# Two and four PSUM banks for the attention's rings, the first expert's pick matrices made by two engines, and matrix products that nobody reads

## What was changed

In the attention the score ring gets two banks (0 and 1) and the back ring four (2 to 5). In both expert layers VectorE makes the first expert's pick matrices of the last two batches straight from `slots`, while GpSimd makes those of the first two; the first four gathers go in the order 0, 2, 1, 3. GpSimd's loop is written out, and its two semaphore steps for the empty places fall away. TensorE gets three runs of products that nobody reads (`idle_products`, 512 columns of bf16 into a bank that is free): 16 at the start of the layer, 22 from three rounds before the end of the selection, 12 behind the transposes of the slots. The title under which the change came also names a scan; the diff has no line of it.

```diff
+    def idle_products(self, pe, count, bank):
+        for _ in range(count):
+            pe.matmul(self.bank[bank][:], self.ident16[:], bcast(self.ident16[:, 0:1], (0, 4), (1, P)), start=True, stop=True)
...
-    RING1, RING2, NPT, NSLOT = 3, 3, 8, 3
+    RING1, RING2, NPT, NSLOT = 2, 4, 8, 3
...
-                act.activation(probT[:, u % NPT, :], k.bank[3 + u % RING2][:], ACT.Exp).then_inc(exped, 1)
+                act.activation(probT[:, u % NPT, :], k.bank[RING1 + u % RING2][:], ACT.Exp).then_inc(exped, 1)
...
+    SHARED = 2
+    NEAR = CAP // 8 - 3
...
-            with pool.Fori(0, E // 2) as i:
-                for s in range(2):
-                    pool.wait_ge(pick_used, i * 2 + s + 1)
-                    pool.tensor_copy(own[:, s, :], slots[:, bass.ds(i * 2 + s, 1), :].rearrange("p e j -> p (e j)")).then_inc(own_ready, 1)
...
+            for e in range(E):
+                s = e % 2
+                if e >= 2:
+                    pool.wait_ge(pick_used, e - 1)
+                pool.tensor_copy(own[:, s, :], slots[:, e, :]).then_inc(own_ready, 1)
+                pool.wait_ge(own_ready, e + 1)
+                for n in range(SHARED if e == 0 else B):
+                    for j in range(n * TPB, (n + 1) * TPB):
+                        last = pool.tensor_scalar(pick[:, s, j, :], number[:], own[:, s, j:j + 1], None, ALU.is_equal)
+                    last.then_inc(pick_ready, 1)
...
             for r in range(CAP // 8):
+                if r == NEAR:
+                    dve.sem_inc(slots_near, 1)
...
+            dve.wait_ge(slots_ready, 1)
+            for n in range(SHARED, B):
+                for j in range(n * TPB, (n + 1) * TPB):
+                    last = dve.tensor_scalar(pick[:, 0, j, :], number[:], slots[:, 0, j:j + 1], None, ALU.is_equal)
+                last.then_inc(pick_by_dve, 1)
...
         def _(pe):
+            k.idle_products(pe, 16, 7)
             norm.tensor(pe)
...
+            pe.wait_ge(slots_near, 1)
+            k.idle_products(pe, 22, 1)
             pe.wait_ge(slot_ready, 1)
...
             last.then_inc(slot_turned, 1)
+            k.idle_products(pe, 12, 1)
             pe.wait_ge(slots_ready, 1)
...
-            for n in range(B):
-                gather(0, 0, n)
+            for n in (0, 2, 1, 3):
+                gather(0, 0, n, True)
+            pe.wait_ge(pick_by_dve, B - SHARED)
```

More of the change, by code:

```diff
@@ L533, in score_back @@
                         pe.wait_ge(exped, u - RING2 + 1)
-                    pe.matmul(k.bank[3 + u % RING2][:], qkT[rows, n % NSLOT, hp, 1, c * P:(c + 1) * P], qmT[rows, n % 2, hp, :], start=True, stop=True)
+                    pe.matmul(k.bank[RING1 + u % RING2][:], qkT[rows, n % NSLOT, hp, 1, c * P:(c + 1) * P], qmT[rows, n % 2, hp, :], start=True, stop=True)
                 for e in range(2):
@@ L538, in score_back @@
                         w = w0 + i * CG
-                        last = pe.matmul(k.bank[3 + u % RING2][i * CG:(i + 1) * CG, :], spread[:], bias_parts[:, n // B % 2, 2 * hp + e, w:w + T],
+                        last = pe.matmul(k.bank[RING1 + u % RING2][i * CG:(i + 1) * CG, :], spread[:], bias_parts[:, n // B % 2, 2 * hp + e, w:w + T],
                                          start=False, stop=True, skip_group_check=True, tile_position=(0, i * CG))
@@ L638, in layer_moe_experts @@
         part_made, part_taken = sem("part_made"), sem("part_taken")
-        own_ready, own_seen, pick_ready, pick_used = sem("own_ready"), sem("own_seen"), sem("pick_ready"), sem("pick_used")
+        own_ready, pick_ready, pick_by_dve, pick_used = sem("own_ready"), sem("pick_ready"), sem("pick_by_dve"), sem("pick_used")
+        slots_near = sem("slots_near")
         xin_ready, xin_copied, h_ready, gelu_done = sem("xin_ready"), sem("xin_copied"), sem("h_ready"), sem("gelu_done")
@@ L662, in _ @@
             pool.wait_ge(number_made, 2)
-            pool.sem_inc(pick_used, 2)
             for i in range(2):
@@ L667, in _ @@
             pool.wait_ge(slots_ready, 1)
-            with pool.Fori(0, E // 2) as i:
-                for s in range(2):
-                    pool.wait_ge(pick_used, i * 2 + s + 1)
-                    pool.tensor_copy(own[:, s, :], slots[:, bass.ds(i * 2 + s, 1), :].rearrange("p e j -> p (e j)")).then_inc(own_ready, 1)
-                    pool.wait_ge(own_ready, i * 2 + s + 1)
-                    pool.sem_inc(own_seen, 1)
-                    for n in range(B):
-                        for j in range(n * TPB, (n + 1) * TPB):
-                            last = pool.tensor_scalar(pick[:, s, j, :], number[:], own[:, s, j:j + 1], None, ALU.is_equal)
-                        last.then_inc(pick_ready, 1)
+            for e in range(E):
[8 more added lines that the diff above has]
+                    last.then_inc(pick_ready, 1)
         @block.scalar
@@ L779, in _, with gather @@
             last.then_inc(slot_turned, 1)
+            k.idle_products(pe, 12, 1)
             pe.wait_ge(slots_ready, 1)
-            def gather(e, s, n):
-                pe.wait_ge(pick_ready, e * B + n + 1)
+            def gather(e, s, n, first=False):
+                if first and n >= SHARED:
+                    pe.wait_ge(pick_by_dve, n - SHARED + 1)
+                else:
+                    pe.wait_ge(pick_ready, n + 1 if first else e * B + n + 1 - (B - SHARED))
                 for j in range(TPB):
```

## The program it belongs to

```python
x = x + _L0_attn_a_ref(_layernorm(x), ...)   # attention, 16 heads of 8, bias from the relative position
x = x + _L0_ffn_ref(_layernorm(x), ...)      # 8 experts, each takes the tokens that score highest for it
x = x + _L0_attn_b_ref(_layernorm(x), ...)
x = x + _L0_ffn_ref(_layernorm(x), ...)
...
# attention
scores = jnp.einsum('bhtd,bhsd->bhts', q, k) / np.sqrt(D_HEAD)
scores = scores + _rpe_bias(T, w1, b1, w2, b2)[None]
out = jnp.einsum('bhts,bhsd->bhtd', jax.nn.softmax(scores, axis=-1), v)
# experts: k = 2 * 512 / 8 = 128 tokens of each batch for each expert
probs = jax.nn.softmax(jnp.einsum('ntd,ed->nte', x, gate_w), axis=-1)
g, m = jax.lax.top_k(probs.transpose(0, 2, 1), k)
xin = x[batch_idx, m]
h = jnp.einsum('nekf,efd->nekd', gelu(jnp.einsum('nekd,edf->nekf', xin, w1)), w2)
out = zeros.at[batch_idx, m].add(g[..., None] * h)
```

## Where the time went without the edit

| | |
|---|---|
| runs shown | 1843.44, 1840.86, 1844.87 us |
| median | 1843.44 us |
| the profiled execution's own time | 1840.44 us |
| its span | 1838.7 us |
| TensorE | busy 1435.4 us (78%), 9138 products |
| VectorE | 1223.6 us (67%) |
| GpSimd | 759.3 us (41%) |
| ScalarE | 730.5 us (40%) |
| attention, from its first work to the end of its block | about 7 to 361 us of the span |
| first expert layer | about 361 to 543 us |
| second expert layer | about 606 to 788 us |

### One profiled run, no edit

How to read it: one execution, slowest core, us unless ns; L and a number is a source line. 1 busy time by engine, 2 the same in 40 slices (tenths; PEclk the granted TensorE clock), 3 DMA queues, 4 the chain that set the end, 5 groups by cost and what they waited for, 6 DMA issues and landing times. The chain is left out here.

```text
span 1838.7 us, 26374 instructions
## 1 busy us (share of the span) xinstructions
PE 1435.4 (78%) x9138; PEld 950.7 (52%) x9138; DVE 1223.6 (67%) x2818; ACT 730.5 (40%) x1218; POOL 759.3 (41%) x944
## 2 busy tenths in 40 slices
PE   3899999728976259974898895699994685569997
PEld 2323222227864248832665664577762484447775
DVE  6766666363565745576998997766658636776665
ACT  2376666521113212156543441444444211244443
POOL 3821211027611166302565664455552230545555
PEclk9699999958999569987999997799997697579999
DMA  2210100000110001000000002100000000210000
GB/s 74 68 52 19 58 2 1 24 1 24 34 22 1 24 12 35 23 17 1 1 1 1 1 1 60 30 1 1 1 1 6 1 1 1 60 30 1 1 1 23
DMA packets 39332, 32.70 MB, mean 18 GB/s; under 512 B 13856, under 2 KB 33392, under 8 KB 39216
## 3 DMA queue, kind: packets, MB, share of 16 engines
q1 hardware_dynamic: 39216, 31.21, 6.2%
HBM read 29.99 MB, written 1.21 MB: 17 GB/s over the span
## 5 line engine op out<-in xcount | busy, mean ns | idle before, releaser
L429 DVE CUSTOM_DVE_ANT_1 la_neg<-bank,la_table 128x512 f32<-128x512 f32 x256 | 165.8, 688 | 63.2 <-PE bank L520 63.2
L1690 DVE SCALAR_TENSOR_TENSOR xn<-xn,bank 128x512 f32<-128x512 f32 x144 | 99.0, 687 | 140.1 <-PE bank L1705 138.6
L1340 PEld LDWEIGHTS bank<-le_diag,le_dtxT 128*128 128x128 f32 x1024 | 126.5, 191 | 80.5 <-issue 59.0
L1340 PE MATMUL bank<-le_diag,le_dtxT 128*128 128x128 f32 x1024 | 142.0, 282 | 25.4 <-DVE le_h L1258 21.2
L1258 DVE TENSOR_TENSOR_SCAN le_h<-le_keep,bank 128x512 f32<-128x512 f32 x128 | 155.2, 1213 | 3.8 <-PE bank L1340 3.8
L1589 ACT ACTIVATE xn<-bank 128x512 f32<-128x512 f32 x144 | 86.1, 598 | 167.4 <-PE bank L1705 166.9
L356 ACT ACTIVATE la_probT<-bank 128x512 f32<-128x512 f32 x256 | 139.1, 598 | 25.9 <-PE bank L539 23.9
L1548 POOL TENSOR_TENSOR lf_h_low<-lf_wu,lf_h_high 128x512 fp32r<-128x512 f32 x84 | 109.3, 1301 | 90.5 <-ACT lf_h_high L1574 90.5
L1548 POOL TENSOR_TENSOR lh_h_low<-lh_wu,lh_h_high 128x512 fp32r<-128x512 f32 x84 | 109.3, 1301 | 90.3 <-ACT lh_h_high L1574 90.3
L1196 ACT ACTIVATE le_keep<-le_dt,le_A 128x512 f32<-128x512 f32 x128 | 92.2, 722 | 133.0 <-DVE le_h L1258 133.0
L1111 POOL TENSOR_TENSOR le_hc<-le_hc 128x512 f32<-128x512 f32 x64 | 81.0, 1266 | 101.4 <-DVE le_hc L1267 97.6
(11 more groups left out here) (599 smaller groups left out, 3698.9 us busy)
## 6 DMA issues: line engine op xcount, KB each, us to landing
la_table<-la_scratch SPq DMA_DIRECT2D x4, 1792.0 KB, 6.6
la_bias_parts<-la_scratch_parts SPq DMA_DIRECT2D x12, 248.0 KB, 5.8
lb_w1s<-in_L_ffn_w_dram SPq DMA_DIRECT2D x8, 256.0 KB, 2.7
lb_w2s<-in_L_ffn_w_dram SPq DMA_DIRECT2D x8, 256.0 KB, 3.1
ld_w1s<-in_L_ffn_w_dram SPq DMA_DIRECT2D x8, 256.0 KB, 2.7
ld_w2s<-in_L_ffn_w_dram SPq DMA_DIRECT2D x8, 256.0 KB, 3.1
out_dram<-x SPq DMA_DIRECT2D x1, 1024.0 KB, 5.1
le_win<-in_L_attn_a_w_in_dram SPq DMA_DIRECT2D x1, 256.0 KB, 2.7
```

What stands on the lines that cost most here:

```text
L429: dve.tensor_tensor_reduce(out=neg[:, u % 2, :].rearrange("p (c i) -> p c i", i=P), in0=k.bank[u % RING1][:].rearrange("p (c i) -> p c i", ...
L1340: last = pe.matmul(k.bank[4 + q % 2][:, j * P:(j + 1) * P], dtxT[:, (g * G2 + bb) * TPB + j, c, :], diag[:, d % DIAGS, j, :], start=True, ...
L1690: dve.scalar_tensor_tensor(gated[:, n % 2, :], sl, 1.0 if t < ET else ALPHA, up, ALU.mult, ALU.mult).then_inc(gated_ready, 1)
```

## On the chip

Run time went down by 1.8%.

The changed kernel takes **1808.49 us** (median of four runs, 1807.05 to 1810.92) against 1842.72 for the kernel before on the same chip: a ratio of **0.9815**, 95% interval 0.9803 to 0.9827, so 34.2 us faster. The forecast was 1814.5. The profiled executions, 1840.44 and 1810.92 us, lie 29.5 apart, their spans 31.3; the first is 2.3 under its kernel's median and the second 2.4 above, so the profiles show less than the medians do. The spans can be cut at five places that both programs have.

What follows compares the result with a forecast made beforehand. TensorE's order of work was taken to set the pace in mid-attention. Attention 16.0 + 2.3 - 1.0 = 17.3 us plus two expert layers at 5.8, 11.6, made 28.9 saved: 1814.5 us, range 1800 to 1835.

Steps and rivals of the forecast that it cites:

- Back ring: Attention: with four banks a pair's second score product no longer waits for an exponential; 1.46 us gained per group of eight steps.
- the last 0.32: Attention, per group: a milder pair wait not gained, since the mix behind it starts only after ScalarE's copy of the mix.
- the end: Attention behind the last scores: some eleven back steps, five with a 0.57 loss, 2.9 us; taken as 2.3.
- Score ring: Attention: with two banks the second score product waits for VectorE's reduction; 0.27 us in one short odd step, 0.05 in another, per group.
- Head of the attention, 1.0: Attention head, TensorE at half clock: two score banks cost 0.22 us per two of 24 products, 2.6 at most; 1.0 booked.
- Picks, 3.5 a layer: Expert layers: first picks shared by VectorE and GpSimd make the last gathers end sooner; 3.5 us saved a layer.
- The fear that VectorE would be held to GpSimd's pace: Expert layers: strictly alternating picks cut the saving to 1.2 or 2.6 us; rival with clock down, 1826, chance 0.12.
- First expert's clock, 1.0 a layer: First expert's first products, 2.07 us where full clock gives half: unread products save 0 to about 2, 1.0 a layer taken.
- Small products, 1.3 a layer: L770 in the expert layers, 6.97 us at 0.50 clock: unread products save 0 to 3.3, 1.3 a layer taken.
- the sign that was to prove me wrong: Slots waiting for unread products in the expert layers: slot transposes 2.1 us late if all twenty-two run at the low level.

## Afterwards

### Why the prediction was right, and where its parts were wrong

- **Back ring.** Right in mechanism and size: pair products no longer split, 1.95 for the even step, 16.39 for the group, and the last 0.32 kept back by ScalarE's copy of the mix. The last three distances between copies of the mix fell from 16.66, 14.07 and 9.94 to 16.38, 12.41 and 8.95: 2.9 for the end, 2.3 forecast. The other twelve fell from 17.57 to 16.38, 1.19 each, forecast 1.14; the prediction's 17.47 was a little short because its stretch takes in shorter steps at its ends. The rings alone gave 17.9 us, of which 17.2 between the copies; forecast 17.3 and 18.3.
- **Score ring.** Right: 0.26 behind a short odd step, forecast 0.27, and 0.04 behind one with eight transposes (0.58 from 212.16 to 212.74, against 0.54), forecast 0.05. With the back ring at three banks the same stall cost 0.3 over the whole attention; it is paid only because the other wait has gone.
- **Head of the attention, 1.0.** Right in mechanism, 0.18 for each two products where 0.22 was forecast. What it comes to over the head is not shown: that place varies by more than 1.0 from execution to execution, with the clock.
- **Picks, 3.5 a layer.** Close: 3.7 and 3.8 at the same clock. The fear that VectorE would be held to GpSimd's pace by the earlier trace rows did not come true. The Trainium skill's rule (SBUF — State Buffer, Who interferes with whom), that VectorE's tensor-scalar in a two-port mode and GpSimd shut each other out, I had read as picks in strict alternation; here VectorE's went through in one go, 0.23 each, and GpSimd lost 0.3 over its eight. Whether these picks run in such a mode no run shows; and the 0.99 of the earlier trace rows, which I took for a sign of that rule, was not a tensor-scalar but an operation with two inputs in SBUF.
- **First expert's clock, 1.0 a layer, put down to unread products.** This step failed twice. The size is 2.7 to 3.4 from the slots to the second products, since the last gathers and not only the first products were slow. And the cause is the sharing: with picks from two engines the gathers stand together, 48 products with one short pause (0.73), and so the clock went up without any unread product too; with gathers 2.3 apart the twelve unread ones ahead of them did not keep it up to the fourth.
- **Small products, 1.3 a layer.** The traced mean is 1.34 (1.85 and 0.83), but nothing shows it to be the sixteen's doing: with them out the small products took 5.07 and 4.74, and the duration varies as much in kernels that never had them. The forecast was right here by chance. With a denser head they took 3.71 in three of four layers and 5.13 in the fourth, so that it always holds the clock is not shown.
- **Total.** 28.9 forecast, 34.2 in the medians, 31.3 in the spans. What was missing is in the experts, 16.7 in the spans instead of 11.6: 1.7 and 2.1 a layer behind the slots (6.2 and 6.6 for 3.5 + 1.0), and 0.6 to 0.7 a layer of faster transposes at the layer's head and of the slots, which I had not counted (0.2 a layer for the slots, the rest at the head). 1.5 was given back behind the scan's start, in code that did not change; that stretch took 1042.8 to 1045.2 in the fourteen profiles, and the cause stays open. Of the sign that was to prove me wrong, slots that wait for unread products, a trace is there: in the second layer the slot transposes start 0.14 behind VectorE's last step, close behind the last unread product, in the first 0.06.

### What to carry to other kernels

When two rings share the PSUM banks, give the extra bank to the one whose wait splits a pair of products, and look for the smaller ring's stall in the shortest steps; it can be hidden as long as the longer wait is there. A faster producer pays twice where TensorE consumes in bursts: the pieces come sooner, and they stand close enough together to keep the clock up. Products that nobody reads helped here where they closed the pauses up to the work they were meant for: five in each pause between the gathers, and a denser head. Sixteen that end 3.3 us ahead of it bought nothing that shows, and 0.6 ahead 0.4 us of transposes but not the small products behind these.

### What the runs showed of the hardware that I had not expected

- VectorE and GpSimd making picks side by side hardly disturb each other: VectorE took 0.21 to 0.23 a pick, with 0.23 between the two that start ahead of GpSimd's first, and GpSimd 9.81 for sixteen instead of 9.33. The 128x8 operation of the earlier trace rows, with both inputs in SBUF, had ended with GpSimd's instruction.
- The clock under the same small products differs between executions of one kernel (6.14 and 4.41), so a term of one or two microseconds at such a place cannot be read from one profile.
- The first mix of the attention came 97.1 to 104.5 us behind the start in fourteen profiles. Among them the 97.1 belongs to the fastest run of its kernel, 1812.94 where its median is 1817.98; its clock had risen for good 9.4 us sooner than in the changed kernel's first (79.2 and 88.6).
